# Softplus and SiLU from ScalarE's own tables in a four-layer image kernel on eight cores

### What does this kernel compute?

```python
x = x + _L0_conv_ref(_gn(x), ...)   # masked 3x3 convolution
x = x + _L1_conv_ref(_gn(x), ...)   # up by 2, leaky ReLU, clip, down by 2
x = x + _L2_conv_ref(_gn(x), ...)   # state-space block
x = x + _L3_conv_ref(_gn(x), ...)   # as the second layer

# in the state-space block:
xz = _conv1x1(input_f, in_w, in_b)
x, z = jnp.split(xz, 2, axis=1)
...
def _ssm(x, xw, dtw, dtb, Al, Dv, g, be):
    ...
    delta = jax.nn.softplus(jnp.einsum('blr,dr->bld', dts, dtw) + dtb)
    A = -jnp.exp(Al)
    dA = jnp.exp(delta[..., None] * A)
    dBx = delta[..., None] * Bs[:, :, None, :] * xt[..., None]
    def step(h, inp):
        da, dbx, c = inp
        h = h * da + dbx
        return (h, jnp.einsum('bdn,bn->bd', h, c))
    ...
    return _layernorm(y, g, be)
...
out = out1 * jax.nn.silu(z)
return _conv1x1(out, out_w, out_b)
```

### What was edited?

Softplus becomes one activation that reads PSUM with its bias and writes the place that sp3 wrote. SiLU becomes one activation likewise, into a buffer of which there are two by turns. Neither function is in the table of the other functions, so ScalarE's program loads tables by hand as it goes through its order. Abs, Exp, Ln, Relu, Square and the three vector operations of the softplus are dropped, and all of SiLU's other steps; GpSimd keeps one memset. Waits and semaphore counts are adapted, and the orders of SyncE, TensorE, ScalarE and VectorE are laid out anew. ScalarE's new order switches tables 36 times after the first load.

```diff
+TABLE_LOG, TABLE_SOFTPLUS, TABLE_SILU = "natural_log_exp_and_others", "softplus", "silu_and_others"
+TABLES = {
+    "ga": [TABLE_LOG], "da": [TABLE_LOG], "lv": [TABLE_LOG], "ax": [TABLE_LOG],
+    "ve": [TABLE_SOFTPLUS], "ze": [TABLE_SILU],
+    "lk": [TABLE_LOG, TABLE_SILU], "dist": [TABLE_LOG, TABLE_SILU],
+}
...
-        zs = sb("zs", [P, HW])
-        sz = sb("sz", [P, HW])
+        sz = sb("sz", [P, 2, HW])
...
-                slot_free.append((v_act, 6 * (4 * s + a[0]) + 1))
+                slot_free.append((v_act, 4 * s + a[0] + 1))
...
-                    nc.scalar.activation(two(z_of_sample(s, 0)), slot[:, :, 0:HALF], ACT.Identity, bias=in_b[:, 1:2]).then_inc(z_copied, 1)
-
-                def zx(s, n):
...
-                        nc.scalar.activation(z_of_sample(s, 1), z_of_sample(s, 1), ACT.Ln, bias=1.0).then_inc(z_act, 1)
-                    else:
-                        nc.scalar.activation(z_of_sample(s, 1), z_of_sample(s, 1), ACT.Exp, scale=-1.0).then_inc(z_act, 1)
+                    elif s == 2:
+                        act.wait_ge(gated, 1)
+                    nc.scalar.activation(two(z_of_sample(s)), slot[:, :, 0:HALF], ACT.Silu, bias=in_b[:, 1:2]).then_inc(z_copied, 1)
...
                     act.wait_ge(slot_full, full("v", s, q))
-
-
-                    if q == 0 and s:
-                        act.wait_ge(slot_full, full("var", s - 1, 2))
-                    if q in (1, 2):
-                        act.wait_ge(sp_vec, 4 * (i - 1) + 3)
-                    if q == 3:
-                        act.wait_ge(slot_full, full("var", s, 1))
-                    nc.scalar.activation(wide(va, n), wide_ps(slot, n), ACT.Identity, bias=dt_b[:, w:w + 1]).then_inc(v_act, 1)
-
-                def sa(s, q):
...
-                    nc.scalar.activation(vb[:, 0:n], va[:, 0:n], ACT.Abs).then_inc(v_act, 1)
-                    act.wait_ge(v_act, 6 * i + 2)
-                    nc.scalar.activation(vb[:, 0:n], vb[:, 0:n], ACT.Exp, scale=-1.0).then_inc(v_act, 1)
-
-                def sb_of(s, q):
...
                     if i:
                         b, before = divmod(i - 1, 4)
                         for j in tiles_of(before):
                             act.wait_ge(dx_in[j], 16 * tile_full(b, before, j))
-                    nc.scalar.activation(x_part(n), vb[:, 0:n], ACT.Ln, bias=1.0).then_inc(v_act, 1)
-                    nc.scalar.activation(ve[:, 0:n], vb[:, 0:n], ACT.Relu, bias=cst[:, 3:4]).then_inc(v_act, 1)
-                    nc.scalar.activation(d_part(n), vb[:, 0:n], ACT.Square, bias=cst[:, 2:3], scale=1.0 / 3.0 ** 0.5).then_inc(v_act, 1)
+                    nc.scalar.activation(wide(d_part(n), n), wide_ps(slot, n), ACT.Softplus, bias=dt_b[:, w:w + 1]).then_inc(v_act, 1)
...
-                nc.scalar.preload_act_table_set("natural_log_exp_and_others")
+                table = TABLE_LOG
+                nc.scalar.preload_act_table_set(table)
                 for kind, s, a in program(ACT_ORDER):
+                    if kind in TABLES and table not in TABLES[kind]:
+                        table = TABLES[kind][0]
+                        nc.scalar.preload_act_table_set(table)
                     do[kind](s, *a)
...
-                    nc.gpsimd.tensor_scalar(z_of_sample(s, 1), z_of_sample(s, 0), 3.0e38, -80.0, ALU.min, ALU.max).then_inc(z_low, 1)
...
-                    nc.gpsimd.tensor_tensor(z_of_sample(s, 1), z_of_sample(s, 1), z_of_sample(s, 0), ALU.mult).then_inc(z_mul, 1)
...
-                def sp1(s, q):
...
-                    nc.vector.scalar_tensor_tensor(out=d_part(n), in0=d_part(n), scalar=13.0 / 16.0, in1=vb[:, 0:n],
-                                                   op0=ALU.add, op1=ALU.mult).then_inc(sp_vec, 1)
-
-                def sp2(s, q):
...
-                    nc.vector.copy_predicated(d_part(n), ve[:, 0:n].bitcast(mybir.dt.uint32), x_part(n)).then_inc(sp_vec, 1)
-
-                def sp3(s, q):
...
-                    nc.vector.scalar_tensor_tensor(out=d_part(n), in0=va[:, 0:n], scalar=0.0, in1=d_part(n),
-                                                   op0=ALU.max, op1=ALU.add).then_inc(sp_vec, 1)
-
                 def sp4(s, q):
...
-                    dve.wait_ge(sp_vec, 4 * i + 3)
+                    dve.wait_ge(v_act, i + 1)
                     nc.vector.tensor_tensor(x_part(n), d_part(n), f_of(s, lev), ALU.mult).then_inc(sp_vec, 1)
```

More of the change, by code:

```diff
@@ L112 @@
 SP_ORDER = """
[L113 to L122, removed]
+load.1@1 load.0@1 spill@0 load.0@2 load.1@2 sx.0.2@0 bcw.0@0 bl.0@0 sx.1.3@0 bcw.1@0 cl.0@0 bl.1@0 cl.1@0 bcw.2@0
+sx.2.2@0 sx.2.0@0 sx.2.3@0 sx.2.1@0 bl.2@0 bl.4@0 cl.2@0 bl.3@0 bl.5@0 cl.3@0 cl.5@0 cl.4@0 sx.3.1@0 sx.3.2@0 sx.3.0@0
+bl.6@0 sx.3.3@0 bl.8@0 cl.6@0 bl.7@0 bl.9@0 spill@1 cl.7@0 cl.8@0 bcw.0@1 bl.0@1 cl.9@0 sx.0.2@1 back@0 sx.1.3@1
+bcw.1@1 bl.1@1 cl.1@1 cl.0@1 sx.2.2@1 bcw.2@1 bl.2@1 cl.2@1 sx.2.1@1 sx.2.0@1 sx.2.3@1 bl.3@1 cl.3@1 bl.5@1 bl.4@1
+cl.5@1 cl.4@1 sx.3.1@1 sx.3.0@1 sx.3.2@1 sx.3.3@1 bl.6@1 bl.7@1 spill@2 bl.8@1 cl.6@1 cl.7@1 load.0@3 bl.9@1 load.1@3
+bcw.0@2 cl.9@1 cl.8@1 bcw.1@2 bcw.2@2 cl.0@2 sx.0.2@2 bl.1@2 bl.0@2 sx.1.3@2 cl.1@2 sx.2.2@2 sx.2.0@2 bl.3@2 store.0@0
+sx.2.1@2 sx.2.3@2 bl.2@2 bl.5@2 store.1@0 cl.3@2 bl.4@2 cl.2@2 cl.4@2 cl.5@2 back@1 bl.6@2 sx.3.1@2 sx.3.0@2 sx.3.2@2
+sx.3.3@2 bl.7@2 cl.7@2 bl.9@2 bl.8@2 cl.6@2 cl.8@2 cl.9@2 bcw.0@3 sx.0.2@3 bcw.1@3 bl.0@3 cl.0@3 bl.1@3 sx.1.3@3
+cl.1@3 sx.2.2@3 sx.2.3@3 bcw.2@3 bl.2@3 sx.2.1@3 sx.2.0@3 bl.3@3 bl.4@3 cl.2@3 cl.3@3 bl.5@3 cl.5@3 bl.6@3 cl.4@3
+sx.3.0@3 sx.3.1@3 bl.7@3 sx.3.3@3 sx.3.2@3 store.0@1 store.1@1 back@2 bl.8@3 cl.6@3 bl.9@3 cl.8@3 cl.7@3 cl.9@3
 store.0@2 store.1@2 store.0@3 store.1@3
@@ new lines @@
+down.1.0.1@0 up.1.0.4@0 up.1.0.5@0 down.1.0.2@0 down.1.0.3@0 gm2.2.1@0 up.1.0.6@0 up.1.0.7@0 down.1.0.4@0 up.1.0.8@0
+down.1.0.5@0 turn.1.1.0@0 turn.1.1.1@0 down.1.0.6@0 down.1.0.7@0 turn.1.1.2@0 turn.1.1.3@0 down.1.0.8@0 gm1.0.0@1
+up.1.1.0@0 up.1.1.1@0 up.1.1.2@0 up.1.1.3@0 down.1.1.0@0 down.1.1.1@0 gm2.0.0@1 down.1.1.2@0 up.1.1.4@0 down.1.1.3@0
+up.1.1.5@0 up.1.1.6@0 up.1.1.7@0 gm2.0.1@1 down.1.1.4@0 down.1.1.5@0 up.1.1.8@0 down.1.1.6@0 down.1.1.7@0 down.1.1.8@0
+gm1.3.0@0 gm2.3.0@0 gm1.3.1@0 gm2.3.1@0 f1@0 f2@0 f3@0 v.0@0 yi.0@0 conv.0.0@1 v.1@0 conv.0.1@1 bc.0@0 conv.0.2@1
@@ new lines @@
+bc.1@0 conv.0.3@1 conv.0.4@1 v.2@0 conv.0.5@1 bc.2@0 red.0@0 red.1@0 z@0 conv.1.0@1 conv.1.1@1 conv.1.2@1 cen.0@0
+conv.1.3@1 conv.1.4@1 conv.1.5@1 gm1.2.0@1 conv.2.0@1 var.0@0 yi.1@0 gm2.2.0@1 red.2@0 red.3@0 turn.1.0.0@1
+turn.1.0.1@1 yi.2@0 cen.1@0 turn.1.0.2@1 turn.1.0.3@1 conv.2.1@1 up.1.0.0@1 up.1.0.1@1 up.1.0.2@1 up.1.0.3@1
+conv.3.0@1 var.1@0 red.4@0 v.3@0 conv.2.2@1 conv.2.3@1 conv.3.1@1 conv.3.2@1 conv.3.3@1 conv.3.4@1 conv.2.4@1
+conv.2.5@1 conv.3.5@1 red.5@0 gm1.2.1@1 gm1.0.0@2 down.1.0.0@1 down.1.0.1@1 gm1.0.1@2 up.1.0.4@1 gm2.0.0@2 up.1.0.5@1
@@ new lines @@
+down.1.0.2@1 up.1.0.6@1 down.1.0.3@1 up.1.0.7@1 gm2.2.1@1 down.1.0.4@1 down.1.0.5@1 down.1.0.6@1 down.1.0.7@1
+turn.1.1.0@1 turn.1.1.1@1 turn.1.1.2@1 turn.1.1.3@1 up.1.0.8@1 up.1.1.0@1 up.1.1.1@1 up.1.1.2@1 red.6@0 down.1.0.8@1
+red.7@0 down.1.1.0@1 up.1.1.3@1 gm2.0.1@2 down.1.1.1@1 up.1.1.4@1 up.1.1.5@1 down.1.1.2@1 up.1.1.6@1 up.1.1.7@1
+cen.2@0 up.1.1.8@1 down.1.1.3@1 down.1.1.4@1 yi.3@0 gm1.3.0@1 down.1.1.5@1 down.1.1.6@1 down.1.1.7@1 down.1.1.8@1
+var.2@0 conv.0.0@2 conv.0.1@2 conv.0.2@2 gm1.3.1@1 gm2.3.0@1 red.8@0 gm2.3.1@1 f1@1 f2@1 f3@1 bc.0@1 bc.1@1 red.9@0
@@ new lines @@
+v.0@1 conv.0.3@2 conv.0.4@2 conv.0.5@2 v.1@1 red.10@0 v.2@1 conv.1.0@2 conv.1.1@2 conv.1.2@2 red.11@0 conv.1.3@2
+cen.3@0 conv.1.4@2 var.3@0 yi.0@1 red.0@1 red.1@1 bc.2@1 conv.1.5@2 conv.2.0@2 cen.0@1 yi.1@1 var.0@1 gm1.2.0@2 bo.0@0
+conv.2.1@2 bo.1@0 conv.2.2@2 z@1 conv.2.3@2 gm2.2.0@2 red.2@1 conv.2.4@2 turn.1.0.0@2 turn.1.0.1@2 red.3@1
+turn.1.0.2@2 turn.1.0.3@2 conv.2.5@2 up.1.0.0@2 up.1.0.1@2 yi.2@1 up.1.0.2@2 cen.1@1 conv.3.0@2 var.1@1 gm1.1.1@0
+up.1.0.3@2 conv.3.1@2 conv.3.2@2 red.4@1 conv.3.3@2 conv.3.4@2 conv.3.5@2 gm1.1.0@0 v.3@1 gm1.2.1@2 down.1.0.0@2
@@ new lines @@
+down.1.0.1@2 up.1.0.4@2 up.1.0.5@2 down.1.0.2@2 up.1.0.6@2 gm2.2.1@2 red.5@1 down.1.0.3@2 down.1.0.4@2 up.1.0.7@2
+up.1.0.8@2 turn.1.1.0@2 turn.1.1.1@2 down.1.0.5@2 turn.1.1.2@2 turn.1.1.3@2 down.1.0.6@2 down.1.0.7@2 up.1.1.0@2
+up.1.1.1@2 down.1.0.8@2 up.1.1.2@2 up.1.1.3@2 up.1.1.4@2 up.1.1.5@2 down.1.1.0@2 down.1.1.1@2 down.1.1.2@2 up.1.1.6@2
+up.1.1.7@2 down.1.1.3@2 up.1.1.8@2 down.1.1.4@2 down.1.1.5@2 gm1.3.0@2 down.1.1.6@2 down.1.1.7@2 down.1.1.8@2
+gm2.3.0@2 red.6@1 red.7@1 gm1.3.1@2 cen.2@1 gm2.3.1@2 yi.3@1 var.2@1 z@2 f1@2 gm1.0.0@3 gm2.1.1@0 gm2.1.0@0 f2@2 f3@2
@@ new lines @@
+bc.0@2 turn.0.0.0@0 red.8@1 bc.1@2 gm1.0.1@3 gm2.0.0@3 red.9@1 turn.0.0.1@0 turn.0.0.2@0 bc.2@2 turn.0.0.3@0
+turn.0.1.0@0 turn.0.1.1@0 up.0.0.0@0 up.0.0.1@0 v.0@2 gm2.0.1@3 up.0.0.2@0 up.0.0.3@0 up.0.0.4@0 turn.0.1.2@0
+down.0.0.0@0 down.0.0.1@0 down.0.0.2@0 up.0.0.5@0 up.0.0.6@0 down.0.0.3@0 down.0.0.4@0 up.0.0.7@0 turn.0.1.3@0 v.1@2
```

(86 more changed lines are left out.)

261 lines of the change are left out of this document (52 added, 209 removed).

### What did one profiled run look like?

How to read it: one execution, slowest core, us unless ns; L and a number is a source line. 1 busy time by engine, 2 the same in 40 slices (tenths; PEclk the granted TensorE clock), 3 DMA queues, 4 the chain that set the end, 5 groups by cost and what they waited for, 6 DMA issues and landing times. The chain is left out here.

```text
span 880.8 us, 11396 instructions; the slowest of 8 cores (873.3 to 880.8 us)
## 1 busy us (share of the span) xinstructions
PE 746.1 (85%) x4164; PEld 503.0 (57%) x4164; DVE 757.2 (86%) x720; ACT 550.6 (63%) x1151; POOL 20.0 (2%) x13
## 2 busy tenths in 40 slices
...
DVE  4673659999999999998999999989998999899522
ACT  4157564676896656756899548466585672484462
...
GB/s 224 119 1 1 1 100 189 107 83 128 118 40 37 140 163 98 49 164 129 62 42 57 170 105 109 132 107 38 21 118 147 55 74 137 174 38 1 19 19 38
...
## 3 DMA queue, kind: packets, MB, share of 16 engines
...
## 5 line engine op out<-in xcount | busy, mean ns | idle before, releaser
L1652 DVE TENSOR_TENSOR_SCAN hb<-da,hb 128x1570 f32<-128x1570 f32 (+2 forms) x88 | 289.1, 3312 | 1.3 <-ACT da L1342 0.8
L934 PE MATMUL ps<-down_k,ys 121*128 121x66 f32 (+2 forms) x1152 | 151.4, 286 | 13.7 <-DVE ys L1513 12.0
L934 PEld LDWEIGHTS ps<-down_k,ys 121*128 121x128 f32 x1152 | 145.8, 201 | 29.9 <-DVE ys L1513 13.4
L912 PE MATMUL ps<-xt,up_k 123*121 123x256 f32 (+2 forms) x512 | 149.4, 435 | 4.3 <-ACT ys L1208 1.9
L848 PE MATMUL ps<-pad,conv_w 128*128 128x392 f32 x432 | 151.6, 499 | 0.0
L1668 DVE TENSOR_TENSOR hb<-hb,c_t 128x3136 f32<-128x3136 f32 (+1 forms) x48 | 143.3, 3002 | 0.1
L1342 ACT ACTIVATE da<-dx_t,a_neg 128x784 f32<-128x784 f32 x128 | 114.2, 944 | 41.1 <-DVE hb L1652 21.2
L1208 ACT ACTIVATE ys<-ps 121x512 f32<-121x512 f32 x144 | 83.9, 593 | 83.5 <-PE ps L912 53.3
L1634 DVE TENSOR_TENSOR hb<-dx_t,b_t 128x3136 f32<-128x3136 f32 x32 | 109.3, 3426 | 8.9 <-DMA dx_t<-dx 5.8
L848 PEld LDWEIGHTS ps<-pad,conv_w 128*128 128x128 f32 x432 | 82.0, 192 | 60.8 <-issue 5.9
L912 PEld LDWEIGHTS ps<-xt,up_k 123*121 123x121 f32 x512 | 82.7, 192 | 51.5 <-ACT ys L1208 20.9
...
## 6 DMA issues: line engine op xcount, KB each, us to landing
...
```

The costliest lines, as they stand in the source:

```text
L912: mm = nc.tensor.matmul(out[0:KP, at:at + len(tiles) * P], up_k[1 - p][0:KP + 2, 4 * a + b, :], x16[0:KP + 2, pa[0]:pa[-1] + 1:2, pb[0]:pb ...
L934: mm = nc.tensor.matmul(img(ps[:, reg, 0:17 * WW])[:, h + h0:h + h1, w + w0:w + w1], ys[0:KP, y % NY, at + n * P:at + (n + 1) * P], down_k ...
L1652: nc.vector.tensor_tensor_scan(h, a, b, 0.0, ALU.mult, ALU.add).then_inc(scan_done, 1)
```

### What were the times without the change?

| | |
|---|---|
| median of 3 runs | 883.36 us (880.52 to 885.83) |
| the profiled execution | 882.6 us; span of its slowest core 880.8 us |
| TensorE busy | 746.1 us (85%) |
| VectorE busy | 757.2 us (86%) |
| ScalarE busy | 550.6 us (63%) |
| GpSimd busy | 20.0 us (2%) |
| mean granted clock of TensorE, the eight cores | 0.914 to 0.931 |
| VectorE's scans (L1652), 88 of them | 289.1 us |
| ScalarE's leaky ReLU (L1208), 144 of them | 83.9 us |
| the softplus's Abs and Exp (L1282, L1284), 16 each | 9.3 us each |

### What was expected?

VectorE was taken to bound the stretch where the change acts: 30.5 us of its work removed less some 5 us of loss gives 25.5, so 883.4 - 25.5, about 858 us, 8 times in 10 between 842 and 876.

### Did it help?

Run time went down by 3.8%.

The changed kernel takes 851.3 us, 0.9624 of the time before (95% interval 0.9549 to 0.9698; 884.6 us x 0.9624). The forecast was 858 us, within 842 to 876. The median over all four runs, 879.09 us, contains two in which the cores of one die had a lower clock; the comparison leaves those out and rests on 851.7 and 850.6 us.

The account below looks back on a forecast made before the run.

Parts of the forecast that it names:

- Work taken from VectorE comes off the time: Three of four vector operations after each softplus removed, 30.5 us; with some 5 us of loss, 25.5 us should be gained.
- VectorE bounds the stretch: From the seventh to the thirty-seventh slice, about 680 us, VectorE is busy at nine tenths in nearly every slice.
- The loads, 46 us: On ScalarE, 36 table loads at 1.28 us each, 46 us, should mostly fill idle time; ScalarE's sum about level or lower.
- VectorE's waits set the loss: On VectorE, the 51.0 us wait for leaky ReLU may lengthen behind loads; the 13.5 us wait for the Square goes.
- The softplus now waits for a spread: The activation reads PSUM directly and waits for the buffer's last spread before freeing the slot; can hold TensorE, no separate size.
- VectorE's term: The 30.5 us of vector operations removed after the softplus, expected to come off the time less some 5 us.
- The way to the other side: Loads fall where VectorE waits for leaky ReLU or a decay factor: 883.4 + 46 - 30.5, about 899 us; slower given 0.07.

### Why was the prediction right on the time and wrong on the way?

The time and its direction were right: 858 us forecast, 851.3 us measured. The main cause was not the one forecast, so it was partly luck that the time came out. **The gain comes with the orders laid anew**: with all the changed steps and 36 table loads, but in the orders of before, the kernel took 888.5 us, 1.0039 (1.0011 to 1.0067) of the time before; in the new orders it takes 851.3 us. That is 37.2 us for the orders, and in the old orders no gain for the steps. In the new orders VectorE's freed time is needed as well: with vector operations on idle data put behind each softplus (31.1 us in all) the changed kernel took 873.5 us, which leaves 11.4 us of the gain.

- *Work taken from VectorE comes off the time, 30.5 us less some 5 us of loss.* This step failed on its size, and on what it needs. With only the three vector operations left out of the kernel before, the gain was 8.4 us of 30.5. In the scan train, the stretch from the first scan to the last, VectorE's work fell by 25.7 us and its idle time rose by 20.8 us.
- *VectorE bounds the stretch.* Right in the main. In either order, the vector operations on idle data cost 21 to 22 us for their 31. They stand in blocks at fixed places, so this bounds from above what operations cost that an order has spread into its holes, as the 8.4 us show.
- *The loads, 46 us, mostly fill ScalarE's idle time.* Right in the new orders: with functions of the loaded table in place of softplus and SiLU, and so no loads, the kernel took 847.3 us, 4 us less. The 36 loads came out as counted (46.2 us). In the old orders the same edit gave 871.0 and 879.8 us against 888.5, so there the loads cost about 9 or 17.5 us. What a load costs depends on what the order put behind it.
- *VectorE's waits set the loss: 51.0 us for the leaky ReLU may grow, and 13.5 us for the softplus's last activation go.* Neither came so. The first fell to 37.0 us and the second only to 10.0, and most of both lies outside the scan train: in it they were 5.2 and 1.0 us before, 4.1 and 1.8 us after. So they say little of the stretch that VectorE bounds.
- *The softplus now waits for a spread before it gives the slot back, which can hold TensorE.* It does. One instance, in the trace of the changed steps in the old orders: the softplus waits 4.95 us, the matmul behind it 4.35 us, and the sums behind that come 5.32 us late for VectorE. Two such late sums cost VectorE 10.1 us there, against 0.7 us in the kernel before. Whether that costs the kernel time was not shown: without loads the late sums stay (10.5 us), and yet the old orders take 871.0 and 879.8 us, about what the kernel before took with its three vector operations left out (876.5 us by the ratio).
- *The relaid orders.* The prediction gave them no term. That is the step that was missing. A sum of measured differences: +24.4 us (one activation each, loads and moved waits, in the old orders, with vector operations on idle data in place of those removed: 909.3 against 884.9), -20.8 us (those operations taken out again), -37.2 us (new orders) = -33.6 us, from 884.9 to 851.3. By another way through the runs it is -8.4 us (the three vector operations left out), +12.0 us (the other changed steps) and the same -37.2 us. So what the steps and VectorE's time are worth in the old orders is not fixed; together they are worth nothing there. The forecast of -25 us came near -33.6 us by luck: VectorE's term was too large for the order that it was read in, and the orders' term was left out.
- *The way to the other side*, loads that fall where VectorE waits, to 899 us: it did not come. The loads cost 4 us in the new orders, and in the old ones, by two executions, 9 or 17.5 of their 46 us.

At the place read in the trace, the new orders keep one engine's wait from passing to the next: where TensorE had the matmul for the next softplus ahead of the last sums of the previous sample, the sums now stand first. Over the train, VectorE's idle time is 62.7 us for the changed steps in the old orders and 29.2 us in the new ones, at the same work (632.6 and 629.3 us); the late sums are 10.1 us of this, and the rest is spread over other waits. Four orders were changed at once, and which of their moves brings how much was not separated. TensorE's mean granted clock in the train is 0.90 of full speed in the old orders and 0.93 in the new ones, and its busy time over the span is 748.3 us and 731.3 us. A part of the gain may thus come through the clock; which led and which followed was not separated. With the vector operations on idle data put into the new orders the clock stayed at 0.93 and TensorE at 731.9 us, at a kernel time of 873.5 us, so the clock did not simply follow the kernel's time.

Whether the new orders would speed the old steps as well is open: the old softplus works in buffers that it shares with the layer norm, and the new orders put its multiply ahead of the layer norm's last use of them, so those orders can't carry it as they stand.
